# Two narrow attentions: one projection per head and operand, parts of the heads laid out through memory off the chip, row maxima placed by transfers

**Trace summary.** The page is one execution under the profiler, slowest core; times in us unless marked ns, Lnnn a source line. Parts: engine busy times, 40 slices in busy tenths (PEclk is TensorE's granted clock), DMA queues, the critical chain, the costliest instruction groups (busy, mean ns, idle before and its releaser), DMA issues.

```text
span 1326.3 us, 25929 instructions
## 1 busy us (share of the span) xinstructions
PE 1072.7 (81%) x8996; PEld 830.9 (63%) x8996; DVE 927.6 (70%) x2235; ACT 702.6 (53%) x1499; POOL 268.7 (20%) x365
## 2 busy tenths in 40 slices
PE   1899999999996799998689700668999996775998
PEld 1778878887884667776444200556777764664886
DVE  4677778778765577878544969455778785886665
ACT  2576576567556255555546964233555554342443
POOL 1000000000000344444001947002332322320000
PEclk9899999999999699999899955786999998996999
DMA  8000000000003000000000000010000001000000
GB/s 317 1 1 1 0 0 0 0 0 0 0 1 113 0 2 2 2 2 2 1 0 0 0 0 0 0 63 1 1 2 2 2 2 64 1 0 0 17 16 32
DMA packets 6226, 21.59 MB, mean 16 GB/s; under 512 B 1408, under 2 KB 3712, under 8 KB 5120
## 3 DMA queue, kind: packets, MB, share of 16 engines
q1 hardware_dynamic: 6144, 20.48, 4.1%
HBM read 18.38 MB, written 2.10 MB: 15 GB/s over the span
## 4 chain that ended last, share of the span: by engine, by line
PE 60%; DVE 20%; ACT 9%; issue 6%; DVEq 2%; POOL 1%; DMA 1%; POOLq 0%; SPq 0%; ACTq 0%
PE bank L483 22%; PE duo L483 7%; PE duo L562 4%; PE duo L672 4%; DVE peaks L1356 3%; PE duo L799 3%; PE duo L787 3%; PE bank L608 3%; PE bank L696 2%; PE bank L492 2%; ACT hi L1007 2%; PE bank L587 2%; DVE rowmax L1280 1%; PE bank L787 1%; DVE q L1365 1%
## 5 line engine op out<-in xcount | busy, mean ns | idle before, releaser
L1356 DVE TENSOR_REDUCE peaks<-duo 128x4 f32<-128x1024 f32 x128 | 155.7, 1217 | 35.7 <-PE duo L672 35.5
L1000 ACT ACTIVATE pT<-duo 128x1024 f32<-128x1024 f32 x128 | 131.1, 1024 | 86.7 <-PE duo L678 81.4
L977 ACT ACTIVATE p<-duo,rowmax 128x128 f32<-128x128 f32 (+1 forms) x256 | 106.0, 424 | 113.2 <-DVE rowmax L1280 112.5
L799 PE MATMUL duo<-downT_w,up 128*128 128x256 f32 x192 | 43.4, 390 | 85.2 <-DVE up L1348 85.2
L1755 POOL TENSOR_SCALAR q_shift<-hi,top_rows 128x256 fp32r<-128x256 f32 x64 | 58.8, 918 | 263.6 <-ACT hi L1007 263.6
L1280 DVE TENSOR_REDUCE rowmax<-duo 128x1 f32<-128x128 f32 (+1 forms) x256 | 78.7, 349 | 45.0 <-PE duo L562 45.0
L672 PE MATMUL duo<-hi,q 32*128 32x256 f32 x512 | 82.1, 334 | 25.3 <-DVE peaks L1356 16.1
L799 PEld LDWEIGHTS duo<-downT_w,up 128*128 128x128 f32 x192 | 37.6, 196 | 91.4 <-DVE up L1348 86.0
L492 PE MATMUL bank<-ident,wide_xn 128*128 128x128 f32 x160 | 31.4, 336 | 74.6 <-DVE wk_lo L1233 27.3
L1007 ACT ACTIVATE hi<-bank 128x512 fp32r<-128x512 f32 x64 | 38.3, 598 | 83.6 <-PE bank L483 83.6
L678 PE MATMUL duo<-q,hi 32*128 32x256 f32 x512 | 80.2, 331 | 1.6 <-DVE q_shift L1374 1.4
(11 more groups left out here) (286 smaller groups left out, 3351.1 us busy)
## 6 DMA issues: line engine op xcount, KB each, us to landing
x<-in_x SPq DMA_DIRECT2D x1, 2048.0 KB, 8.2
ctxT<-in_ctxT SPq DMA_DIRECT2D x1, 2048.0 KB, 8.4
expertT_w<-in_expertT SPq DMA_DIRECT2D x1, 2048.0 KB, 7.9
c_tok<-in_c_tok SPq DMA_DIRECT2D x1, 2048.0 KB, 9.2
out<-y SPq DMA_DIRECT2D x4, 512.0 KB, 2.9
wq<-in_wq SPq DMA_DIRECT2D x1, 1024.0 KB, 10.2
wk<-in_wk SPq DMA_DIRECT2D x1, 1024.0 KB, 12.3
wv<-in_wv SPq DMA_DIRECT2D x1, 1024.0 KB, 14.5
```

The costliest lines, as they stand in the source:

```text
L799: last = pe.matmul(bank[u][:, tt * D:(tt + 1) * D], o_stage[u][:, m, tt * P:(tt + 1) * P], downT_w[:, m, :], start=m == 0, stop=m == FT - 1)
L977: last = act.activation(a.p[:, h % a.p_ring, col:col + nk], bank[SCORES_IN[h]][:, col:col + nk], ACT.Exp, bias=rowmax[:, h, qt:qt + 1], ac ...
L1000: act.activation(a.pT[:, g % 4, :], duo[1][:], ACT.Exp).then_inc(s.exp, 1)
L1356: dve.tensor_reduce(a.peaks[:, g // 2 % 2, g % 2 * 2:g % 2 * 2 + 2, :].rearrange("p i q -> p (i q)"), duo[0][:].rearrange("p (q k) -> p q ...
```

**Timings so far.**

- time, median of 3 (lowest to highest): 1332.05 us (1327.43 to 1333.3)
- the profiled execution: 1328.08 us, span 1326.3 us
- busy over the span: PE 81%, PEld 63%, DVE 70%, ACT 53%, POOL 20%
- DMA over the span: 21.59 MB, mean 16 GB/s
- instructions: 25929

**Task.**

```python
def _L0_xattn_ref(xq, xk, xv, Wq, Wk, Wv, Wo, bo):       # the second stage; xk = xv = ctx_1024
    NUM_HEADS, HEAD_DIM = 16, 16
    def proj(x, W):
        y = jnp.einsum('bse,fe->bsf', x, W)
        return y.reshape(x.shape[0], x.shape[1], NUM_HEADS, HEAD_DIM)
    q, k, v = proj(xq, Wq), proj(xk, Wk), proj(xv, Wv)
    dot = scaling * jnp.einsum('bmhf,bnhf->bhmn', q, k)
    attn = jax.nn.softmax(dot, axis=-1)
    out = jnp.einsum('bhmn,bnhf->bmhf', attn, v)
    return jnp.einsum('bmhf,ehf->bme', out, Wo_hf) + bo

x = x + _L0_xattn_ref(_layernorm(x), ctx_1024, ctx_1024, ...)
x = x + _L0_ffn_ref(_layernorm(x), ...)
x = x + _L1_attn_ref(_layernorm(x), w_attn, w_out)        # the fourth stage: the same, with k and v from x, 16 heads of 16
```

**Modification.** The projection weights of queries and keys are no longer doubled: a job `t` projects 8 heads in 128 rows, and there are two of them in a batch, not four. Its high and low parts are written by six transfers from SyncE's queue into an image in memory off the chip, which has 32 rows for each head and, written once ahead of the narrow stages, zeros and rows of ones; one transfer reads the image back into `heads`, from which both products of scores are made. The maxima of 8 heads are transposed at once into 8 rows, split in two parts of 8 rows by ScalarE and VectorE, and put into rows 16 and 17 of the heads by four transfers (`shifts`), where before a full tile was transposed and added. GpSimd's work on the rows goes away. The jobs are placed anew over the slots, queries and keys are made one batch ahead, the transposed scores come six slots after the scores and not three, and `heads` is kept twice and `v` three times.

```diff
-NARROW_JOBS = {0: (("nm3", -1), ("oT1", -1), ("t1", 0)), 1: (("v0", 0),), 2: (("nm0", 0), ("oT2", -1), ("t2", 0)), 3: (("v1", 0),),
-               4: (("nm1", 0), ("oT3", -1), ("t3", 0)), 5: (("xT", 1), ("mixT", -1)), 6: (("nm2", 0), ("oT0", 0), ("t0", 1)),
-               7: (("o", -1),)}
+NARROW_JOBS = {0: (("nm1", -1), ("mixT", -2)), 1: (("oT0", -1), ("t0", 1)), 2: (), 3: (("oT1", -1), ("v0", 1), ("v1", 1)),
+               4: (("nm0", 0),), 5: (("oT2", -1), ("t1", 1)), 6: (("xT", 2),), 7: (("oT3", -1), ("o", -2))}
 PAIRS = H // 2
-LAG = 3
+LAG = 6
...
+    images = [nc.dram_tensor(f"images{t}", (2, P, 4, S), F32).ap() for t in range(2)]
...
-        tiles = H * PAD // P
-        a.hi = sb(f"hi{n}", [P, tiles, 2, S], F32R, where)
-        a.q, a.q_shift, a.k_ones = (sb(f"{m}{n}", [P, tiles, S], F32R, where) for m in ("q", "q_shift", "k_ones"))
-        a.v = [sb(f"v{n}_{u}", [P, TT, H, PAD], F32, where) for u in range(2)]
+        a.hi, a.lo = ([sb(f"{part}{n}_{u}", [P, 2, S], F32R, where) for u in range(2)] for part in ("hi", "lo"))
+        a.heads = [[sb(f"heads{n}_{u}{t}", [P, 2, 4, S], F32R, where) for t in range(2)] for u in range(2)]
+        a.v = [sb(f"v{n}_{u}", [P, TT, H, PAD], F32, where) for u in range(3)]
         a.wv_parts, a.wo_parts = ([sb(f"nw{m}_{part}{n}", [P, DC, D], F32R, where) for part in ("hi", "lo")] for m in "vo")
-        a.peaks = sb(f"peaks{n}", [P, 2, 4, TT], F32, where)
-        a.peaks_apart = [sb(f"peaks_apart{n}_{u}", [P, TT, P], F32, where) for u in range(2)]
+        a.peaks = sb(f"peaks{n}", [P, 2, TT, H // 2], F32, where)
+        a.peak_rows = [[sb(f"peak_{part}{n}_{u}", [H // 2, S], F32R, where) for part in ("hi", "lo")] for u in range(2)]
...
-                    if new % 2 == 0:
-                        wait_kept(f"t{slot // 2}", b)
-                        pe.wait_ge(s.k_ones, new // 2 + 1)
+                    if new % 4 == 0:
+                        pe.wait_ge(s.spread[new // 4 % 2], 16 * (b + 1))
                     if new:
                         pe.wait_ge(s.rowmax, new)
                 if old is not None:
-                    if old % 2 == 0:
-                        wait_kept(f"nm{old % PAIRS // 2}", old // PAIRS)
+                    if old % 4 == 0:
+                        pe.wait_ge(s.shifted[old // 4 % 2], 64 * (old // PAIRS + 1))
...
-                            t, r = slot // 2, slice((slot % 2 * 2 + i) * PAD, (slot % 2 * 2 + i + 1) * PAD)
-                            scored = pe.matmul(duo[0][:, to], (a.q, a.q_shift)[part][r, t, at], (a.hi[:, :, 1], a.k_ones)[part][r, t, :],
-                                               start=part == 0, stop=part == 1)
+                            u, t, r = b % 2, slot // 2, slice((slot % 2 * 2 + i) * PAD, (slot % 2 * 2 + i + 1) * PAD)
+                            scored = pe.matmul(duo[0][:, to], a.heads[u][t // 2][r, t % 2, 2 * part, at],
+                                               a.heads[u][t // 2][r, t % 2, 2 * part + 1, :], start=part == 0, stop=part == 1)
...
-                    n = b * 4 + int(name[2])
-                    pe.wait_ge(s.peaks, n + 1)
+                    n = b * 2 + int(name[2])
+                    pe.wait_ge(s.rowmax, 4 * n + 4)
                     for qt in range(TT):
-                        last = pe.transpose(to[:, qt * P:(qt + 1) * P], a.peaks_apart[n % 2][:, qt, :], ident[:])
+                        last = pe.transpose(to[0:H // 2, qt * P:(qt + 1) * P], a.peaks[:, n % 2, qt, :], ident[:])
...
+                elif name[:2] == "nm":
+                    t = int(name[2])
+                    act.wait_ge(s.made[k], n + 1)
+                    if b:
+                        act.wait_ge(s.shifted[t], 64 * b)
+                    act.activation(a.peak_rows[t][0][:], frm[0:H // 2, 0:S], ACT.Copy).then_inc(s.peak_hi, 1)
...
-                    dve.wait_ge(s.hi, b * 4 + t + 1)
-                    dve.scalar_tensor_tensor(out=a.q[:, t, :], in0=a.hi[:, t, 0, :], scalar=lo_rows[:], in1=frm[:, 0:S],
-                                             op0=ALU.mult, op1=ALU.add)
-                    dve.tensor_tensor(a.k_ones[:, t, :], frm[:, S:2 * S], a.hi[:, t, 1, :], ALU.subtract).then_inc(kept, 1)
-                elif name == "v1":
-                    dve.wait_ge(s.made[k], n + 1)
-                    dve.tensor_copy(a.v[b % 2][:, 1, :, 0:HD1], frm[:, 0:D].rearrange("p (h d) -> p h d", d=HD1)).then_inc(kept, 1)
+                    dve.wait_ge(s.hi, b * 2 + t + 1)
+                    hi, lo = (part[t][:].rearrange("p a n -> p (a n)") for part in (a.hi, a.lo))
+                    dve.tensor_tensor(lo, frm[:], hi, ALU.subtract).then_inc(kept, 1)
                 elif name[:2] == "nm":
                     t = int(name[2])
-                    dve.wait_ge(s.made[k], n + 1)
-                    dve.tensor_tensor(a.q_shift[:, t, :], a.q_shift[:, t, :], frm[:, 0:S], ALU.add).then_inc(kept, 1)
+                    dve.wait_ge(s.peak_hi, b * 2 + t + 1)
+                    dve.tensor_tensor(a.peak_rows[t][1][:], frm[0:H // 2, 0:S], a.peak_rows[t][0][:], ALU.subtract).then_inc(kept, 1)
...
-            def part_peaks(n):
...
-                pool.wait_ge(s.rowmax, 2 * n + 2)
-                pool.tensor_copy(hi.bitcast(F32R), a.peaks[:, n % 2]).then_inc(s.peak_hi, 1)
-                pool.wait_ge(s.peak_hi, n + 1)
-                pool.tensor_tensor(lo, a.peaks[:, n % 2], hi, ALU.subtract).then_inc(s.peaks, 1)
-
-            def set_rows(b, t):
-
-                pool.wait_ge(s.hi, b * 4 + t + 1)
-                pool.tensor_scalar(a.q_shift[:, t, :], a.hi[:, t, 0, :], top_rows[:], None, ALU.mult)
-                k, n = nth_job(f"t{t}", b)
-                pool.wait_ge(s.kept[k], n + 1)
-                pool.tensor_scalar(a.k_ones[:, t, :], a.k_ones[:, t, :], top_rows[:], one_rows[:], ALU.mult, ALU.add).then_inc(s.k_ones, 1)
...
+        sp.wait_ge(patterned, 1)
+        for t in range(2):
+            sp.dma_start(images[t].rearrange("a p i n -> p a i n")[:, :, 2:4].rearrange("p a i n -> p a (i n)"),
+                         pattern[:].rearrange("p i n -> p (i n)").unsqueeze(1).to_broadcast([P, 2, 2 * S])).then_inc(imaged, 16)
+        sp.wait_ge(imaged, 32)
...
+        def spread(s, a):
+            def heads(b, t):
+
+                u = b % 2
+                k, n = nth_job(f"t{t}", b)
+                sp.wait_ge(s.kept[k], n + 1)
+                if b:
+                    sp.wait_ge(s.spread[t], 16 * b)
+                for image, half, made in ((0, 0, a.hi[t][:, 0, :]), (0, 1, a.lo[t][:, 0, :]), (1, 0, a.hi[t][:, 1, :]), (1, 1, a.hi[t][:, 1, :]),
+                                          (2, 0, a.hi[t][:, 0, :]), (3, 0, a.lo[t][:, 1, :])):
+                    sp.dma_start(images[t].rearrange("a (j h r) i n -> h (a j) r i n", h=2, r=HD1)[half, :, :, image],
+                                 made.bitcast(F32)).then_inc(s.written[t], 16)
+                sp.wait_ge(s.written[t], 16 * 6 * (b + 1))
+                if b >= 2:
+                    sp.wait_ge(s.turned, (b - 2) * PAIRS + 4 * t + 4)
+                sp.dma_start(a.heads[u][t][:].rearrange("p a i n -> p a (i n)").bitcast(F32),
+                             images[t].rearrange("a p i n -> p a (i n)")).then_inc(s.spread[t], 16)
+
+            def shifts(b, t):
+
+                k, n = nth_job(f"nm{t}", b)
+                sp.wait_ge(s.kept[k], n + 1)
+                for part in range(2):
+                    for half in range(2):
+                        sp.dma_start(a.heads[b % 2][t][HD1 + part:P:PAD, half, 2, :].bitcast(F32),
+                                     a.peak_rows[t][part][4 * half:4 * half + 4, :].bitcast(F32)).then_inc(s.shifted[t], 16)
+
+            for b in range(-2, B + 2):
+                for slot in range(PAIRS):
+                    for name, of in narrow_jobs(b, slot):
+                        if name[0] == "t":
+                            heads(of, int(name[1]))
+                        elif name[:2] == "nm":
+                            shifts(of, int(name[2]))
+
+        spread(s1, a1)
...
+        spread(s2, a2)
...
-        "wq0": doubled(v["L0_xattn_Wq"]), "wk0": doubled(v["L0_xattn_Wk"]), "wv0": chunks(v["L0_xattn_Wv"].T),
...
+        "wq0": chunks(v["L0_xattn_Wq"].T), "wk0": chunks(v["L0_xattn_Wk"].T), "wv0": chunks(v["L0_xattn_Wv"].T),
```

More of the change, by code:

```diff
@@ L148, in tile @@
     return (g if m >= 0 else g - 1, m % FT) if there else None
-NARROW_JOBS = {0: (("nm3", -1), ("oT1", -1), ("t1", 0)), 1: (("v0", 0),), 2: (("nm0", 0), ("oT2", -1), ("t2", 0)), 3: (("v1", 0),),
-               4: (("nm1", 0), ("oT3", -1), ("t3", 0)), 5: (("xT", 1), ("mixT", -1)), 6: (("nm2", 0), ("oT0", 0), ("t0", 1)),
-               7: (("o", -1),)}
+NARROW_JOBS = {0: (("nm1", -1), ("mixT", -2)), 1: (("oT0", -1), ("t0", 1)), 2: (), 3: (("oT1", -1), ("v0", 1), ("v1", 1)),
+               4: (("nm0", 0),), 5: (("oT2", -1), ("t1", 1)), 6: (("xT", 2),), 7: (("oT3", -1), ("o", -2))}
 PAIRS = H // 2
-LAG = 3
+LAG = 6
 def narrow_jobs(b, slot):
```

(64 more changed lines are left out.)

51 lines of the change are left out of this document (25 added, 26 removed).

**Outcome.** Change in run time: +8.8%.

| | before | after |
|---|---|---|
| time, median of 4 | 1331.67 us | 1447.4 us (1437.67 to 1457.7) |
| ratio, 95% interval | | 1.0883 (1.0842 to 1.0923) |
| span of the profiled execution | 1326.3 us | 1435.9 us |
| instructions | 25929 | 24891 |
| DMA over the span | 21.59 MB | 80.76 MB |

The account below looks back on a forecast made before the run. TensorE was taken to bound the narrow stages, busy 23.4 of 25 us. From 1332 us, 10 less over steady batches and 26 more for both stages' openings and closes gave 1348; predicted 1346 us, range 1295 to 1400.

Parts of the forecast that it names:

- The opening: Start of each narrow stage: six writes and a 1 MB read before first scores, about 10 us against 2 of copies.
- the length of the new chain: Maxima after their transpose: two copies about 1 us, four issues at 0.49 us, landing 2 us; 5 us, twice a batch.
- the close of each stage: End of each narrow stage: three more exponentials and one more chain of maxima, about 7 us.
- 10 less for all fifteen: Steady batches: waits give back most of the gain; 6 to 20 us less remain over 15 batches, 10 taken.
- a batch of 22.6 us: Steady batch: each half is three slots of 6.3 us plus the 5 us chain; 23.5 if a transfer queues behind the image.
- a batch of 20.5 us without waits: Steady batch with nothing new in the way: 3.3 us of TensorE work removed from 23.9, 50 us less over 16 batches.
- The forecast of about 1305 us for covered transfers: Strongest opposing case: small transfers land within the covering slot or slots stretch over them, batch 20.5 us; faster given 0.3.

Follow-up runs that it names:

- A lag of seven with the swap: The changed kernel with LAG 7 instead of 6 and the two pairs in each group of four heads taken in reverse order for the transposed scores: 1516.5 us.

**Why the prediction was wrong.**

**The way was right, the size was not.** The forecast was slower, 1346 us with a range of 1295 to 1400; measured were 1447.4 us, 116 more than before where 14 were forecast. The opening and the length of the new chain were sized about right. What failed is the length of a batch, where the slots between the chains were reckoned too short and two costs were missing, and the close of each stage, sized at a third. By the traces the first seven batches of the two stages cost 45 us more than before, where the forecast had 10 less for all fifteen; the two closes 45 where it had 14; the two openings 19 where it had 12.

**The step that failed: a batch of 22.6 us; measured were 27.2.** A batch has eight slots, one for each pair of heads. The forecast made half a batch of 5 us, in which the maxima go through transposes, copies and transfers, and of three further slots at 6.3 us together. The two slots with that chain took 8.9 us, not 10. The other six took 18.3 us where 12.6 were reckoned: 7.8 us for three of them and 10.5 for the three that hold the output projection and its transposes. In the kernel before, the slots of the same numbers took 8.3 and 9.5 us, and no row gave 6.3. It does not fit the forecast's own figures either: a batch of 20.5 us without waits has slots of 2.6 us on average, and two open waits of 2.7 us on top make 25.9 us, not 22.6. With 25.9 the fifteen batches come out 30 us longer than before and not 10 shorter, and the sum at about 1388 us. The rest of the miss in a batch is the rows and the clock, below.

**The main cause of the slower kernel: TensorE waits for the maxima's transfers, and too little covers them.** The prediction had this wait: it said that the transposed scores would wait for two copies, four small transfers and their landing, 5 us, with one slot over it and 2.7 us open. Measured were, in one batch, 4.8 us from the transposed maxima to the burst of score products that reads them (4.4 us on the other side of a batch), and in steady batches a standstill of TensorE of 0.7 to 2.6 us, twice a batch. With one slot more between the two, the weighing moved along and the halves of the rows kept apart, most of that wait is gone with the same transfers: the kernel took 1343.8 us, 65 us less than the 1409.2 us of the changed kernel with only the rows put apart. The slots with the stall fell from 6.0 and 3.8 us to 2.6 and 2.5, a batch from 26.1 to 22.3 us, 3.8 x 16 = 61 us. From 500 to 625 us TensorE stood still for 24.4 us in front of the bursts that read transferred maxima; covered, for 8.7. That run changes the lag and the seats of the weighing and of five jobs together, so the 65 us belong to the covered chain with what its stall drags along, not to one instruction. The 65 us and the 38 of the next step make 103 of the 116.

**A step that was missing: which rows meet in a burst.** The prediction left the burst, the 16 score products that open a slot, as long as before. A head has 32 rows, and products in different rows run side by side. At a lag of three slots the new and the old pair of heads lie in different halves of the rows, four products start together and a burst takes 0.67 us; at a lag of six they lie in the same half, two start together and it takes 1.14. With that alone undone, by turning round two pairs in each four, the changed kernel took 1409.2 us instead of 1447.4, 38 us less; with that alone brought into the kernel before it took 1366.2 instead of 1331, 35 us more. Three of the slots without a chain took 7.8 us, and 6.6 with the rows put apart. The Trainium skill has the rule (TensorE: Matmul & The Clock Gate, "Part 3: Packing small matmuls — row/col tiling"): small products overlap when their operands' start partitions put them in distinct row groups. The trace agrees, with 0.01 us between four starts before and 0.12 us between pairs after. The two lines that had to be read against each other were `LAG` and the slice of rows: six is even, three was odd.

**What follows a stall: half the clock.** The prediction kept full speed. The stretches of 5 us of the changed kernel with the rows put apart show what TensorE did before its clock fell (windows; busy us and instructions of PE, PEld, DVE, ACT and POOL, then the granted clock, DMA share, GB/s):

```profile
570.00:575.00 5.00, 5.00 (x70) 3.72 (x70) 3.69 (x8) 3.94 (x7) 0.00 (x0) 1.00 0.42 120
575.00:580.00 5.00, 1.66 (x21) 1.49 (x23) 2.23 (x4) 0.95 (x2) 3.81 (x4) 0.85 0.68 241
580.00:585.00 5.00, 5.00 (x51) 2.95 (x47) 2.04 (x3) 2.25 (x4) 0.51 (x1) 0.50 0.38 121
```

It stood still for 3.3 us, then worked from 580 to 585 us without a gap at 0.50, 1.2 in place of 2.4 GHz. The weighing behind the stall takes 1.93 us where it takes 1.07 (timeline of the same kernel):

```profile
572.11 1.07 PE L698 MATMUL bank<-pT,v 128*32 128x256 f32 x16
...
579.38 0.58 PE L674 MATMUL duo<-heads 32*128 32x256 f32 x2 [3.34 <-issue]
...
580.54 1.93 PE L698 MATMUL bank<-pT,v 128*32 128x256 f32 x16
```

In the kernel before TensorE stands still for less than 0.7 us at a time in a steady batch, and its clock is 1.00 from 500 to 625 us; the changed kernel has 0.92. The kernel before with the slow bursts alone still has 1.00, so it is the standstill and not the slow burst that goes with the lower clock. Shorter standstills did not give the clock back: with the read of the image cut to 128 KB none was longer than 1.4 us in that stretch, and the clock was 0.88; with the chain covered it was 0.94. The faster bursts gained only 1.1 us a batch. TensorE reached the end of its work sooner, and the chain that it then waited for became longer, 5.7 to 6.4 us against 4.6 to 5.6, as the read of the image went out right ahead of the maxima's transfers.

**Opening: about right.** The forecast was 8 us more for the trip through memory, less 1 to 2 for smaller weights. The first scores come 9.5 us later in stage two. The chain of waits of the changed kernel shows the trip (start us, us, what; the issues of the writes, the landing of the last, the read, the first burst), 12.4 us from 439.86 to 452.27:

```profile
439.86 0.74 SPq L1874
...
443.13 3.58 DMA images<-lo
446.72 5.51 DMA heads<-images
452.27 1.24 PE duo L674 x8
```

**Close: sized at a third.** The forecast was 7 us, for three more exponentials and one more chain; measured are 22.2 us over the last batch and what follows it, some 3 of them in the batch itself. There is little work left between the waits, and the clock is low (windows of the changed kernel, then of the one with the covered chain):

```profile
650.00:700.00 50.00, 40.17 (x308) 26.43 (x307) 16.18 (x33) 17.90 (x25) 0.00 (x0) 0.62 0.01 2
```

```profile
625.00:650.00 25.00, 19.17 (x230) 12.38 (x230) 11.19 (x39) 13.11 (x19) 0.00 (x0) 1.00 0.01 3
```

With the chain covered and the rows apart the close costs 7.3 us more than before, the size that was forecast.

**Where the gain went.** Half of the projections are gone, and it shows once the chain is covered: a batch takes 22.3 us where it took 23.9, 7.8 us less over the first seven batches of stage two. The later first scores (9.4 us) and the longer close (7.3 us) take more than that back, so even that kernel is 12 us, 0.9%, slower than the one before. The forecast of about 1305 us for covered transfers had a batch at 20.5 us and 26 us for openings and closes. The batch is 1.8 us longer, 29 us over sixteen, with a stall of 1.4 us or more left in each, where the maxima queue behind the read of the image; the openings and closes cost 33 us. In the changed kernel that queueing is not the main cause: with the read cut to 128 KB it took 1433.7 us, 14 us less, and the steady batch of stage two was no shorter.

**Left open.** How much of the 65 us is the standstill itself and how much the half clock behind it; the traces show both together. What the cover gives while the rows are still together was not measured cleanly, and what small reads give once they are apart not at all. A lag of seven with the swap (1516.5 us) and without (1430.5 us) was to part them from the rows, but put the weighing into the slots of the projections, where exponential, weighing, copy, transposes and projection follow one another in 4.1 us.

**What to carry to other kernels.**

When the distance between two interleaved streams of small products changes, check which rows of the array they share at the new distance: the rows decide how many run at once, and an odd or even lag can be the whole of it. A round trip by small transfers does not get shorter with the work around it, here 4.4 us from transposes to reader, and 5.7 to 6.8 us with a read of 1 MB just ahead on the same queue; count the slots that lie between its start and its reader, and the work in them at its new, shorter length, before its instructions are counted. Slots are not equal: add up the ones that lie there, and hold the sum against the length of the whole batch. A stall on TensorE can cost more than its own length, since the work behind it can run at half the clock.

**What the runs showed of the hardware.**

- Small transfers queue behind a large one issued before them on the same queue: 3 us from the last issue to the reader with a read of 1 MB issued 0.4 us ahead of them, 1.2 us without. The Trainium skill (DMA: Bandwidth & Descriptors, "Two DMAs through the same engine are not ordered") says that within one queue of an engine descriptors start in order, which these numbers agree with.
- 59 MB more of traffic, at 41% of the DMA engines' time, did not slow two operations of VectorE and ScalarE: the maxima over 1024 columns took 1221 ns on average where they took 1217, the exponential 1024 both times.
- The seat of one job can cost nearly as much as the whole change: at a lag of seven, with the weighing in the slots of the projections a batch took 27.3 us and the kernel 1430.5; with the weighing one slot later, and what hangs on it moved too, 22.3 and 1343.8.
